# Scores paired with maxima of the other half of the rows, three places for probabilities, and the second batch prepared in the loop

### Which function is being tuned?

```python
# x: (4, 1024, 128); 16 heads of 8 values
def attn(x):
    q, k, v = split(x @ W_qkv + b_qkv, 3)          # each (4, 1024, 16, 8)
    energy = einsum('bqhe,bkhe->bqhk', q, k)
    a = softmax(energy, axis=-1) / sqrt(128)
    return einsum('bihv,bvhd->bihd', a, v).reshape(x.shape) @ W_out + b_out

def ffn(x):
    h = x @ W_exp + b_exp                          # 512 wide
    h = gelu(butterfly(h, up_weights) + up_bias)   # 9 stages
    return butterfly(h, down_weights) @ W_con + b_con + down_bias

x = x + layernorm(attn(layernorm(x)))
x = x + layernorm(ffn(layernorm(x)))
```

### What does the change do?

- In a half-step TensorE's order becomes: a score of side 0, the max product of side 1, a part of `weigh_v`, the max product of side 0, a score of side 1. Before, it was both max products, both scores, a part of `weigh_v`. The wait for a free place of max banks now stands before the product of side 1, which comes first.
- The parts of `weigh_v` run half a step later against the scores, the first step of a unit (all 512 columns at once) a whole half-step later again, and `pr` has places for three steps instead of two. `copy_o` comes one step later.
- The eight pieces of the second batch move: before, five stood among the 13 steps ahead of the loop; now all stand in the loop.
- ScalarE's copy of `dn_y` out of PSUM, for which TensorE waits before the first max product, moves ahead of the loads of `qx` and of the two long copies into `kx` (L666).

```diff
@@ -47,13 +47,13 @@
 
 PIECES_OF_BATCH = (("xt", 0), ("xt", 1), ("k", 0), ("k", 1), ("v", 0), ("v", 1), ("q", 0), ("q", 1))
 PIECE_STEPS = (10, 12, 14, 17, 19, 21, 23, 26)
-FIRST_PIECE_STEPS = (3, 5, 7, 9, 11, LEAD + 1, LEAD + 3, LEAD + 5)
+FIRST_PIECE_STEPS = tuple(LEAD + s for s in (2, 4, 6, 10, 12, 14, 18, 20))
 NPIECES = len(PIECES_OF_BATCH)
 
 
 def piece_at(c):
 
-    if c < LEAD + 10:
+    if c < LEAD + 22:
         return FIRST_PIECE_STEPS.index(c) if c in FIRST_PIECE_STEPS else None
     b, local = (c - LEAD) // BATCH + 1, (c - LEAD) % BATCH
     if 2 <= b < B and local in PIECE_STEPS:
@@ -161,7 +161,7 @@
         qx = sb("qx", [P, NG, 2, QH], FP32R)
         kx = sb("kx", [P, NG, 2, N], FP32R)
         vst = sb("vst", [P, 2, KT, NG, HG, VW])
-        pr = sb("pr", [P, 4, 2, QH])
+        pr = sb("pr", [P, 6, 2, QH])
         mx = sb("mx", [P, 2, 2, 2 * QT, 2])
         negm = sb("negm", [P, 32])
         mt = sb("mt", [P, 32])
@@ -653,6 +653,8 @@
                 act.wait_ge(part2_ready if n == 1 else part1_ready, parts_of(1))
                 act.dma_start(q_dram[0, 0, :, :, n].rearrange("g s e j t -> (e j) (g s) t"),
                               qkp[:, 0, n % 2, 0:QH].bitcast(FP32)).then_inc(q_stored[0], 16)
+            act.wait_ge(setup_mm, 2)
+            nc.scalar.copy(dn_y[:, 1, :], ps[:, 4, :]).then_inc(setup_copied, 1)
             act.wait_ge(q_stored[0], QST)
             for side in range(2):
                 for rep in range(PARTS):
@@ -666,8 +668,6 @@
                 nc.scalar.copy(kx[rows, 1:NG, :, :].rearrange("p g j t -> p g (j t)"),
                                kx[rows, 0:1, :, :].rearrange("p g j t -> p g (j t)").bitcast(FP32)
                                .to_broadcast([ROWS - PROD, NG - 1, 2 * N])).then_inc(ones_copied, 1)
-            act.wait_ge(setup_mm, 2)
-            nc.scalar.copy(dn_y[:, 1, :], ps[:, 4, :]).then_inc(setup_copied, 1)
 
             def read_piece(n):
                 (kind, half), b = PIECES_OF_BATCH[n % NPIECES], n // NPIECES + 1
@@ -706,11 +706,11 @@
             for s in range(TOTAL):
                 for n in range(HG):
                     act.wait_ge(exp_scores, HG * s + n + 1)
-                    if n == 0 and s > 1:
-                        act.wait_ge(pv_done, s - 1)
-                    nc.scalar.activation(pr[:, 2 * (s % 2) + n // 2, n % 2, :],
+                    if n == 0 and s > 2:
+                        act.wait_ge(pv_done, s - 2)
+                    nc.scalar.activation(pr[:, 2 * (s % 3) + n // 2, n % 2, :],
                                          ps[:, SCORE_BANKS[scores.place("s", s, n)], :], ACT.Exp).then_inc(exp_done, 1)
-                    if n == 1 and s % STEPS == 0 and s > 0:
+                    if n == 1 and s % STEPS == 1 and s > 1:
                         copy_o(s // STEPS - 1)
                 if piece_at(s + LEAD) is not None:
                     read_piece(piece_at(s + LEAD))
@@ -1032,43 +1032,42 @@
                     by, count = before
                     pe.wait_ge({"max": max_read, "exp": exp_done, "piece": piece_read}[by], count)
 
-            def max_pair(c, k):
+            def max_side(c, k, side):
                 u, r = c // STEPS, c % STEPS
                 g, j, t = u % NG, r // QT, r % QT
-                if c == STEPS and k == 0:
-                    pe.wait_ge(ones_copied, 2)
-                    pe.wait_ge(zeros_ready, 4)
-                if r == 0 and k == 0:
-                    pe.wait_ge(q_loaded[g], LOAD * (u // NG + 1))
-                    if u // NG % 2 == 0:
-                        pe.wait_ge(k_loaded[g], LOAD * (u // (2 * NG) + 1))
-                place_read(maxima.before("max", c, k))
+                if side == 1:
+                    if c == STEPS and k == 0:
+                        pe.wait_ge(ones_copied, 2)
+                        pe.wait_ge(zeros_ready, 4)
+                    if r == 0 and k == 0:
+                        pe.wait_ge(q_loaded[g], LOAD * (u // NG + 1))
+                        if u // NG % 2 == 0:
+                            pe.wait_ge(k_loaded[g], LOAD * (u // (2 * NG) + 1))
+                    place_read(maxima.before("max", c, k))
                 banks = ps[:, MAX_BANKS[maxima.place("max", c, k)], :]
-                for side in range(2):
-                    nc.tensor.matmul(banks[:, side, :], side_rows(qx, SROWS, side)[:, g, j, t * P:(t + 1) * P],
-                                     side_rows(kx, SROWS, side)[:, g, j, k * 512:(k + 1) * 512],
-                                     start=True, stop=True).then_inc(max_scores, 1)
-
-            def score_pair(s, j):
+                nc.tensor.matmul(banks[:, side, :], side_rows(qx, SROWS, side)[:, g, j, t * P:(t + 1) * P],
+                                 side_rows(kx, SROWS, side)[:, g, j, k * 512:(k + 1) * 512],
+                                 start=True, stop=True).then_inc(max_scores, 1)
+
+            def score(s, n):
                 u, kt = s // STEPS, s % STEPS
-                g = u % NG
-                if kt == 0 and j == 0:
+                g, j, side = u % NG, n // 2, n % 2
+                if kt == 0 and n == 0:
                     pe.wait_ge(m_loaded[u % 2], MLOAD * (u // 2 + 1))
-                for side in range(2):
-                    place_read(scores.before("s", s, 2 * j + side))
-                for side in range(2):
-                    nc.tensor.matmul(ps[:, SCORE_BANKS[scores.place("s", s, 2 * j + side)], :],
-                                     side_rows(kx, ROWS, side)[:, g, j, kt * P:(kt + 1) * P],
-                                     side_rows(qx, ROWS, side)[:, g, j, :],
-                                     start=True, stop=True).then_inc(exp_scores, 1)
+                place_read(scores.before("s", s, n))
+                nc.tensor.matmul(ps[:, SCORE_BANKS[scores.place("s", s, n)], :],
+                                 side_rows(kx, ROWS, side)[:, g, j, kt * P:(kt + 1) * P],
+                                 side_rows(qx, ROWS, side)[:, g, j, :],
+                                 start=True, stop=True).then_inc(exp_scores, 1)
 
             def weigh_v(s, part):
+
                 u, kt = s // STEPS, s % STEPS
                 b, g = u // (2 * NG), u % NG
-                if kt == 0 and part == 1:
+                if s < 0 or (kt == 0 and part == 0):
                     return
                 t = slice(0, QH) if kt == 0 else slice(part * QH // 2, (part + 1) * QH // 2)
-                if part == 0:
+                if part == 0 or kt == 0:
                     pe.wait_ge(exp_done, HG * (s + 1))
                 if kt == 0:
                     pe.wait_ge(o_bank_free, u + 1)
@@ -1076,9 +1075,9 @@
                         pe.wait_ge(piece_split, splits_before(piece_of("v", b, 1) + 1))
                 for h in range(HG):
                     last = nc.tensor.matmul(ps[32 * h:32 * h + VW, 5, t], vst[:, b % 2, kt, g, h, :],
-                                            pr[:, 2 * (s % 2) + h // 2, h % 2, t],
+                                            pr[:, 2 * (s % 3) + h // 2, h % 2, t],
                                             start=(kt == 0), stop=(kt == STEPS - 1 and part == 1))
-                if kt == 0 or part == 1:
+                if part == 1:
                     last.then_inc(pv_done, 1)
 
             def make_piece(n):
@@ -1160,27 +1159,27 @@
                     project_out(n // 3 - 1)
 
             for c in range(LEAD):
-                max_pair(c, 0)
-                max_pair(c, 1)
+                for k in range(2):
+                    for side in (1, 0):
+                        max_side(c, k, side)
                 if piece_at(c) is not None:
                     make_piece(piece_at(c))
             for s in range(TOTAL):
-                if s + LEAD < TOTAL:
-                    max_pair(s + LEAD, 0)
-                score_pair(s, 0)
-                if s > 0:
-                    weigh_v(s - 1, 0)
-                if s + LEAD < TOTAL:
-                    max_pair(s + LEAD, 1)
-                score_pair(s, 1)
-                if s > 0:
-                    weigh_v(s - 1, 1)
+                for j in range(2):
+                    score(s, 2 * j)
+                    if s + LEAD < TOTAL:
+                        max_side(s + LEAD, j, 1)
+                    weigh_v(s - 2 + j, 1 - j)
+                    if s + LEAD < TOTAL:
+                        max_side(s + LEAD, j, 0)
+                    score(s, 2 * j + 1)
                 if s == TOTAL - 1:
                     project_out(2)
                     transpose_x1(0)
                 if piece_at(s + LEAD) is not None:
                     make_piece(piece_at(s + LEAD))
                 beside_attention(s - (TOTAL - 11))
+            weigh_v(TOTAL - 2, 1)
             weigh_v(TOTAL - 1, 0)
             weigh_v(TOTAL - 1, 1)
```

### What did one profiled run look like?

The page is one execution under the profiler, slowest core; times in us unless marked ns, Lnnn a source line. Parts: engine busy times, 40 slices in busy tenths (PEclk is TensorE's granted clock), DMA queues, the critical chain, the costliest instruction groups (busy, mean ns, idle before and its releaser), DMA issues.

```text
span 864.2 us, 17436 instructions
## 1 busy us (share of the span) xinstructions
PE 771.4 (89%) x6564; PEld 344.6 (40%) x6564; DVE 709.0 (82%) x954; ACT 655.2 (76%) x1201; POOL 259.7 (30%) x327
## 2 busy tenths in 40 slices
PE   4178999999999999999999999999999999899995
PEld 2033333333333343333333433333333333346874
DVE  6487899999998878999998789999999999456672
ACT  2504888888888878888888888888888888777674
POOL 5512433633333458443301210000000000023664
PEclk9557999999999999999999999999999999999999
DMA  7921111163231102453300002422200001010101
GB/s 195 157 61 35 37 43 44 43 189 67 44 67 44 44 20 91 138 138 86 52 23 15 13 13 69 115 44 43 44 19 19 20 19 34 8 39 31 46 25 49
DMA packets 35540, 49.33 MB, mean 57 GB/s; under 512 B 13955, under 2 KB 23428, under 8 KB 34438
## 3 DMA queue, kind: packets, MB, share of 16 engines
q1 hardware_dynamic: 31074, 37.07, 18.4%
q0 software_dynamic: 2592, 9.44, 3.3%
q10 hardware_dynamic: 1796, 1.76, 0.8%
HBM read 32.25 MB, written 15.99 MB: 56 GB/s over the span
## 4 chain that ended last, share of the span: by engine, by line
PE 83%; ACT 8%; issue 4%; DVE 4%; POOL 1%; DMA 1%; ACTq 0%; POOLq 0%; DVEq 0%
PE ps L1078 32%; PE ps L1048 22%; PE ps L1060 18%; ACT pr L711 5%; PE ps L1203 3%; PE ps L1197 2%; DVE mx L840 2%; PE ps L1099 2%; ACT kx L666 1%; PE ps L1004 1%; PE ps L1140 1%; PE ps L1009 1%; DMA q_parts<-qkp 1%; PE ps L1127 1%; POOL rs L593 0%
## 5 line engine op out<-in xcount | busy, mean ns | idle before, releaser
L840 DVE TENSOR_REDUCE mx<-ps 128x2 f32<-128x1024 f32 x512 | 622.3, 1224 | 91.2 <-PE ps L1048 80.9
L711 ACT ACTIVATE pr<-ps 128x512 f32<-128x512 f32 x1024 | 556.5, 595 | 95.3 <-PE ps L1060 94.5
L1078 PE MATMUL ps<-pr,vst 128*9 128x256 f32 (+1 forms) x3840 | 311.6, 396 | 0.0
L1048 PE MATMUL ps<-kx,qx 62*128 62x512 f32 x1024 | 259.2, 505 | 28.1 <-ACT dn_y L670 19.0
L1060 PE MATMUL ps<-qx,kx 64*128 64x512 f32 x1024 | 225.2, 424 | 44.8 <-ACT pr L711 44.7
L1048 PEld LDWEIGHTS ps<-kx,qx 62*128 62x128 f32 x1024 | 98.0, 189 | 253.9 <-issue 206.0
L1060 PEld LDWEIGHTS ps<-qx,kx 64*128 64x128 f32 x1024 | 109.2, 184 | 95.0 <-ACT pr L711 73.8
L551 POOL CAST mparts<-mt 128x32 fp32r<-128x32 f32 x32 | 6.7, 211 | 415.9 <-DVE mt L855 415.9
L1078 PEld LDWEIGHTS ps<-pr,vst 128*9 128x9 f32 x3840 | 57.0, 88 | 118.5 <-issue 62.3
L692 ACT COPY osb<-ps 128x512 f32<-128x512 f32 x32 | 18.8, 586 | 24.4 <-PE ps L1078 24.4
L1203 PE MATMUL ps<-wdn,wst 128*128 128x128 f32 x256 | 32.6, 278 | 0.8 <-ACT wst L729 0.8
(11 more groups left out here) (102 smaller groups left out, 393.9 us busy)
## 6 DMA issues: line engine op xcount, KB each, us to landing
kx<-k_parts SPq DMA_DIRECT2D x64, 128.0 KB, 4.3
qx<-q_parts SPq DMA_DIRECT2D x124, 64.0 KB, 3.1
q_parts<-qkp SPq DMA_DIRECT2D x21, 256.0 KB, 5.4
wst<-L_ffn_up_weights POOLq DMA_DIRECT2D x9, 512.0 KB, 4.3
wst<-L_ffn_down_weights POOLq DMA_DIRECT2D x9, 512.0 KB, 4.1
k_parts<-qkp SPq DMA_DIRECT2D x8, 512.0 KB, 4.9
o_sums<-osb SPq DMA_DIRECT2D x128, 18.0 KB
o_in<-o_sums SPq DMA_DIRECT2D x16, 144.0 KB
```

What stands on the lines that cost most here:

```text
L711: nc.scalar.activation(pr[:, 2 * (s % 2) + n // 2, n % 2, :], ps[:, SCORE_BANKS[scores.place("s", s, n)], :], ACT.Exp).then_inc(exp_done, 1)
L840: nc.vector.tensor_reduce(mx[:, c // STEPS % 2, :, c % STEPS, k], ps[:, MAX_BANKS[maxima.place("max", c, k)], :], AX.X, ALU.max).then_inc( ...
L1048: nc.tensor.matmul(banks[:, side, :], side_rows(qx, SROWS, side)[:, g, j, t * P:(t + 1) * P], side_rows(kx, SROWS, side)[:, g, j, k * 512: ...
L1078: last = nc.tensor.matmul(ps[32 * h:32 * h + VW, 5, t], vst[:, b % 2, kt, g, h, :], pr[:, 2 * (s % 2) + h // 2, h % 2, t], start=(kt == 0) ...
```

### How fast was the old version?

| what | value |
| --- | --- |
| time, median of 3 | 867.04 us (866.89 to 867.27) |
| the profiled execution | 866.02 us, span 864.2 us |
| TensorE matmuls busy (PE) | 771.4 us, 89% |
| VectorE busy (DVE) | 709.0 us, 82% |
| ScalarE busy (ACT) | 655.2 us, 76% |
| GpSimd busy (POOL) | 259.7 us, 30% |
| max reductions on VectorE, L840 | 512, mean 1224 ns |
| exponentials on ScalarE, L711 | 1024, mean 595 ns |
| chain that ended last, by engine | PE 83%, ACT 8%, issue 4%, DVE 4% |

### What did the forecast say?

TensorE set the pace before; afterwards the holding of two max places would bound half-steps at 1.40 us. 867 - 30 - 8 + 78 + 9 = 916, less 18, gave 898 us, 8 times in 10 between 866 and 918.

### What happened to the run time?

The kernel after takes 901.41 us (median of 4, 901.13 to 902.8) against 867.01 us beside it: ratio 1.04, 95% interval 1.0382 to 1.0418. It is slower by 4%, 34.4 us. The prediction said 898 us, between 866 and 918.

What follows compares the result with a forecast made beforehand.

Steps and rivals of the forecast that it cites:

- the limit of the loop: In the loop before the change, TensorE sets the pace at 1.24 us a half-step; VectorE just fits in.
- The loop of a place: Per place of max banks, first max product to end of reduction: 2.8 us; with two places, half-steps of at least 1.40 us.
- half-steps of 1.40 instead of 1.24 us: In the loop, longer holding of the two places slows 486 half-steps, adding 78 us.
- 9 us for more work in the loop at a unit's start: At a unit's start, the 512-column weigh_v and VectorE's small maxima chain add some 0.3 us a unit, 9 us.
- 18 us taken off: Off the sum of 916 us, for lone products maybe ending sooner and pieces falling partly into TensorE's new slack.
- the stall saved: Once a unit VectorE starves while ScalarE copies sums out; saving 1.0 us in each of about 30 units, 30 us.
- may end sooner than pairs: In the loop, max products that run alone may take less time than pairs; part of the reason for subtracting 18 us.
- pieces fall into TensorE's new waits: In the loop, the pieces partly fill TensorE's new slack; part of the reason for subtracting 18 us.
- the start of the kernel: Ahead of the loop, operands of the first max product should be there some 8 us sooner.
- the dn_y copy: At the start, the first max product idled 19.02 us for this copy, behind 10.64 us of kx copies; some 8 us gained.
- about even: Five pieces move from ahead of the loop into it, with about no net effect on time.
- The strongest way to the other side: In the loop, early release avoids waiting for places, half-steps stay at 1.24 us: 829 us; faster overall had chance 0.2.

### Why was the prediction right?

**The main cause.** The change puts a part of weigh_v (the product of the probabilities with the values) between the two max products that fill one place of PSUM banks, so each place is taken longer, and with two places the loop from product to product through the reduction, 2.80 us, became longer than TensorE's own work in a step, 2.44 to 2.48 us. The step went from 2.48 to 2.79 us and the kernel from 867.0 to 901.4 us. With weigh_v moved out from between the two products, and everything else of the change kept, it took 829.5 us: the placement costs 71.9 us, and the rest of the change gains 37.9 us against the 867.4 us measured beside it.

**Who set the pace before.** The prediction took TensorE for the limit of the loop, although VectorE's reduction (1.23 us) nearly filled a half-step (1.24 us) too. As against VectorE that was right: with reductions of 0.69 us in place of 1.23 us the kernel before kept its 1.24 us half-steps and took 859.2 us, 8.2 us less, and its trace shows a gain only ahead of the loop. ScalarE had waits of its own, of 0.16 us after every two exponentials, but weigh_v waited for it every second half-step; how much of a half-step hangs on that was not tested alone.

**The loop of a place.** The prediction added up how long a place is taken: from the first max product to weigh_v, to the second product, to the reduction, and the reduction itself. It was priced at 0.42 + 0.55 + 0.56 + 1.24 and a little, 2.8 us; measured are 0.43 + 0.55 + 0.54 + 1.28 = 2.80 us, a half-step of 1.395 us where 1.40 was forecast. That the reduction is a part of this loop is shown by the run of the changed kernel with reductions of 0.69 us: half-steps of 1.22 us, 812.7 us in all. The forecast said that a place is waited for; in fact only one of the two is, and the other follows it. The Trainium skill, page "Perfetto Trace Analysis", section "Matmuls", advises that independent groups of matmuls rotate through different PSUM banks, so that reading one overlaps with the next. The trace agrees only as far as it goes: both kernels rotate two places and both overlap, yet the changed one waits 0.3 us a step, because rotation hides a reduction only while the time that a place is held fits into the round.

**Terms that were off, and luck in the sum.** For the placement the prediction had 78 us (half-steps of 1.40 instead of 1.24 us), 9 us for more work in the loop at a unit's start, and 18 us taken off: 69 us, where 71.9 us were measured. The size of the 18 us was luck. By the prediction's terms a unit was to grow by 2.6 - 1.0 + 0.3 = 1.9 us (half-steps, the stall saved, the added work). It grew by 1.35 us: a unit is now 8 x 2.79 + 0.5 us, where it was 16 x 1.24 + 1.6. The steps cost 2.5 us of it, almost as priced, and the start of a unit, with its one 512-column weigh_v, gave back 1.1 us instead of 0.7. Over 30.4 units the terms were some 15 us too high, and that is what the 18 us made good.

The reasons given for the 18 us cover little of it. One was that lone products "may end sooner than pairs". From the start of the lone product of side 0 to its reduction are 0.54 us, from the start of a pair before 0.56 us, so this is 0.02 us a step, 5 us in 243 steps. The Trainium skill, page "TensorE: Matmul & The Clock Gate", section "Why this matters for your kernels", says that matmuls of few rows in separate row groups run at once, and that a single one of 32 rows takes the same time as one of 128. The trace agrees with the first: a pair of 62 rows took 0.50 us before, and one that starts by itself (651.94 us) takes 0.50 us now; with 128 rows no run compares it. The other reason, that pieces fall into TensorE's new waits, held: 0.71 us a piece instead of 0.87, 3.8 us for 24.

**What was gained.** The sum had 30 us from the stall at a unit's start and 8 us from the start of the kernel, 38 us, and the kernel with weigh_v ahead of the four products is 37.9 us faster than before. The total is right and its parts are not.

The first exponential does come 8.0 us sooner in the kernel after, but the dn_y copy, to which the prediction gave all of it, brought 1.9 us: freed of it, TensorE's first max product waited for the load of qx instead, until 36.43 us. The other 6.1 us lie between the first max product and the first exponential (29.6 us against 35.7), where five pieces fewer stand, called "about even". With the max products ahead of the scores again, as before the change, this stretch took 30.8 us: about 1 us is due to the first score standing ahead of them now, and about 5 us is left for the pieces, which in the loop cost 3.6 to 4.3 us (0.71 to 0.87 us each).

In the loop, with weigh_v ahead of the four products, a unit takes 20.24 us against 21.47 us, 1.2 us less where 1.0 was forecast. Of that 0.39 us hangs on the order of the four products: with both max products first and both scores last a unit took 20.63 us and the kernel 839.5 us, 10.0 us more, a gain that the prediction did not have. Against this stands one wait near the end of the loop for the rows of maxima. In that unit the load of these rows was issued 8.6 to 9.3 us after the store of them, in other units 2.5 us after; before the change it was 6.5 us there, and nothing waited. The kernel after lost 2.4 us by it, the one with weigh_v ahead 5.1 us:

```profile
699.04 0.79 PE L1058 MATMUL ps<-qx,kx 64*128 64x512 f32 x1 [2.94 <-DMA qx<-m_rows]
```

TensorE stood idle for 2.9 us there, and from 699 to 705 us its granted clock was 0.51, the lower level of 1.2 GHz, against 1.00 at 694 to 696 us: a product took 0.79 us instead of 0.50. Why the rows came late in that one unit is not shown.

**The strongest way to the other side.** It named 829 us, for the case that the places are not waited for. The case did not occur in the changed kernel. The run in which nothing lies between the two products took 829.5 us, so the price came out, though by the parts just told and not by half-steps of 1.24 us: they are 1.22 us.

### What carries over to other kernels?

For each buffer that one engine fills and another empties, add up the whole time that a place is held, from the first write into it to the release, and divide by the number of places: if that is over the time in which the producer alone would fill one place, the loop sets the pace, though neither engine is the limit by itself. Here it was 2.80 / 2 = 1.40 us against 1.22 to 1.24 us. So where two writers in a row fill one place (here two products, one for each side), other work belongs ahead of the first and not between them, unless the places are released early enough: with reductions of 0.69 us the same order cost nothing. Two engines that each wait for the other once a round, as here 73 and 60 times, are the sign of it.

### What did the runs show of the hardware that was not expected?

- Four 512-column products of alternating sides and a 256-column weigh_v take 1.22 us in both orders of the mixed pairs, with weigh_v between the max products or ahead of them, as long as nothing is waited for. The order of the kernel before ran at 1.24 to 1.25 us, and its weigh_v waited for an exponential every second half-step.
- The order in which a score of one side goes with a max product of the other, and a score stands first, was 1.2% faster than alike pairs with the scores last (829.5 against 839.5 us), with the same work on each engine. Which of the two does it is open.
- Halving what a reduction reads takes it from 1.22 to 0.69 us; from these two widths some 0.16 us of it (an estimate, 2 x 0.69 - 1.22) do not depend on the width.
- An idle stretch of 2.9 us on TensorE was followed by some 6 us at a granted clock of 0.51, so that the unit lost 5.1 us.
